# State-space tokenizer: the 256th power multiplies the readout, not the Krylov columns, and one product per head reads both halves

**Trace summary.** The page is one execution under the profiler, slowest core; times in us unless marked ns, Lnnn a source line. Parts: engine busy times, 40 slices in busy tenths (PEclk is TensorE's granted clock), DMA queues, the critical chain, the costliest instruction groups (busy, mean ns, idle before and its releaser), DMA issues.

```text
span 3073.6 us, 72887 instructions
## 1 busy us (share of the span) xinstructions
PE 2934.1 (95%) x31876; PEld 2718.9 (88%) x31876; DVE 1581.2 (51%) x3207; ACT 858.7 (28%) x1655; POOL 177.7 (6%) x139
## 2 busy tenths in 40 slices
PE   7999996999998799999999999999999999999999
PEld 6798784676766799999999999999999999999999
DVE  5655644777776654444444444444444444444443
ACT  3544441333332322222222222222222222222222
POOL 1011001222222000000000000000000000000000
PEclk9999997999999899999999999999999999999999
DMA  1201102222222400000000000000000000000000
GB/s 56 62 15 49 49 7 77 57 68 71 67 71 63 140 27 7 13 18 19 7 13 18 19 7 13 19 19 7 13 19 19 7 13 19 19 7 13 19 13 7
DMA packets 41574, 93.87 MB, mean 31 GB/s; under 512 B 4785, under 2 KB 5681, under 8 KB 40273
## 3 DMA queue, kind: packets, MB, share of 16 engines
q1 hardware_dynamic: 41297, 89.47, 10.2%
HBM read 64.02 MB, written 25.43 MB: 29 GB/s over the span
## 4 chain that ended last, share of the span: by engine, by line
PE 64%; DVE 2%; issue 1%; ACT 0%; DMA 0%; SPq 0%; POOL 0%; DVEq 0%; POOLq 0%
PE ps_ffn L1542 21%; PE ps_ffn L1543 20%; PE ps_ffn L1544 20%; DVE f_rest_lo L1388 1%; PE ps_ffn L1651 1%; PE ps_ffn L1601 0%; PE ps_ffn L1641 0%; PE ps_ffn L1614 0%; PE ps_ffn L1613 0%; PE ps_ffn L1612 0%; DVE f_y L1475 0%; ACT f_y_hi L1329 0%; DVE f_gate L1468 0%; DVE f_y_lo L1477 0%; DMA f_select<-in_select 0%
## 5 line engine op out<-in xcount | busy, mean ns | idle before, releaser
L1542 PE MATMUL ps_ffn<-f_x_hi,arena 128*128 128x208 f16 x1600 | 405.7, 254 | 36.2 <-issue 35.7
L1544 PE MATMUL ps_ffn<-f_x_hi,arena 128*128 128x208 f16 x1600 | 405.8, 254 | 0.0
L1543 PE MATMUL ps_ffn<-f_x_lo,arena 128*128 128x208 f16 x1600 | 405.7, 254 | 0.0
L1329 ACT ACTIVATE f_y_hi<-f_y 128x416 f16<-128x416 f32 x280 | 153.9, 550 | 669.8 <-DVE f_y L1475 669.8
L1542 PE MATMUL ps_ffn<-f_am_hi,arena 128*128 128x208 f16 x1280 | 324.2, 253 | 0.9 <-DVE f_am_lo L1461 0.9
L1543 PE MATMUL ps_ffn<-f_am_lo,arena 128*128 128x208 f16 x1280 | 324.1, 253 | 0.0
L1544 PE MATMUL ps_ffn<-f_am_hi,arena 128*128 128x208 f16 x1280 | 324.1, 253 | 0.0
L1475 DVE SCALAR_TENSOR_TENSOR f_y<-ps_ffn,f_gate 128x416 f32<-128x416 f32 x280 | 165.5, 591 | 301.3 <-PE ps_ffn L1544 238.7
L1468 DVE TENSOR_TENSOR f_gate<-f_gate,f_weight 128x416 f32<-128x416 f32 x280 | 164.8, 588 | 257.5 <-ACT f_gate L1326 254.3
L1542 PE MATMUL ps_ffn<-f_sum_hi,f_rest_hi 128*128 128x208 f16 x1120 | 283.1, 253 | 0.0
L1544 PE MATMUL ps_ffn<-f_sum_hi,f_rest_lo 128*128 128x208 f16 x1120 | 282.9, 253 | 0.0
(11 more groups left out here) (247 smaller groups left out, 7069.4 us busy)
## 6 DMA issues: line engine op xcount, KB each, us to landing
f_stage<-in_w_ffn SPq DMA_DIRECT2D x20, 448.0 KB, 4.4
f_rows<-mixed SPq DMA_DIRECT2D x20, 416.0 KB
f_resid<-mixed SPq DMA_DIRECT2D x20, 416.0 KB
out<-f_resid SPq DMA_DIRECT2D x20, 416.0 KB
b_stage<-in_w_ffn SPq DMA_DIRECT2D x16, 513.0 KB, 3.6
tokens<-arena SPq DMA_DIRECT2D x16, 512.0 KB, 5.2
b_rows<-tokens SPq DMA_DIRECT2D x16, 512.0 KB, 4.0
resid<-tokens SPq DMA_DIRECT2D x32, 256.0 KB, 2.7
```

Source lines behind the costliest of these rows:

```text
L1329: cp(y_hi[:, par, slot], src, ACT.Copy).then_inc(S["yhi"], 1)
L1542: mm(out_ap, hi, x, start=start, stop=False, skip_group_check=skip)
L1543: mm(out_ap, hi, xl, start=False, stop=False, skip_group_check=skip)
L1544: return mm(out_ap, lo, x, start=False, stop=stop, skip_group_check=skip)
```

**Starting point.**

| what | value |
|---|---|
| median of 3 runs (lowest, highest) | 3074.85 us (3074.2, 3075.35) |
| the profiled execution's own time | 3075.4 us |
| its span | 3073.6 us, 72,887 instructions |
| granted TensorE clock, mean | 0.986 |
| TensorE matmul busy | 2934.1 us (95%) |
| VectorE busy | 1581.2 us (51%) |
| ScalarE busy | 858.7 us (28%) |
| GpSimd busy | 177.7 us (6%) |

**Task.**

```python
H, N, L = 64, 64, 512                       # heads, complex state size, sequence length
dA = solve(I - dt/2 * A, I + dt/2 * A)      # complex 64x64 per head, real form 128x128
dB = dt * solve(I - dt/2 * A, B)
x, A_ = dB[..., None], dA                   # the Krylov columns dB, dA dB, dA^2 dB, ...
while x.shape[-1] < L:
    x = concatenate([x, einsum('hnm,hml->hnl', A_, x)], axis=-1)
    A_ = A_ @ A_
k = einsum('chn,hnl->chl', C, x).real       # C: 64 readout channels per head
```

**Change tried.** With y the first 256 Krylov columns, the readout of the second half is C (A^256 y). The new kernel computes (C A^256) y: a round `project` multiplies the 256th power, as it comes out of the squaring, by the 64 readout columns of each head, and the result is put beside the readout. One round `read` then has 128 stationary columns (both readouts) over 256 moving columns per head. The last transposition, the last doubling and the second read round are gone. The Krylov buffer has 256 columns a head, `rows` has 128 partitions of 256 columns, and the four stores of a set all leave after the one read round, with rows of 1 KB where they had 2 KB. The steps for the next set's norms move one level earlier, its Newton start behind the last squaring.

```diff
--- before.py
+++ after.py
@@ -49,11 +49,12 @@
         inv32 = sb("inv32", [P, SET, P], F32)
         corr32 = sb("corr32", [P, SET, P], F32)
 
-        wide = sb("wide", [P, SET, P + L], F32)
-        power, krylov = wide[:, :, 0:P], wide[:, :, P:P + L]
+        HALF = L // 2
+        wide = sb("wide", [P, SET, P + HALF], F32)
+        power, krylov = wide[:, :, 0:P], wide[:, :, P:P + HALF]
         power_t = arena[:, 0:SET * P].rearrange("p (h m) -> p h m", m=P)
-        read_t = sb("read_t", [P, SET, CHANNELS], F32)
-        rows = arena[0:CHANNELS, SET * P:SET * (P + L)].rearrange("p (h l) -> p h l", l=L)
+        read_t = sb("read_t", [P, SET, 2 * CHANNELS], F32)
+        rows = arena[:, SET * P:SET * (P + HALF)].rearrange("p (h l) -> p h l", l=HALF)
         attn_stage = sb("attn_stage", [P, 4, 512], F32)
         attn_hi, attn_lo = attn_pair
         half_dt = sb("half_dt", [P, H], F32)
@@ -105,13 +106,13 @@
         rounds += [("transpose", -1), ("seed", 0)]
         for k in range(LEVELS - 1):
             rounds += [("square", k), ("transpose", k)]
-        rounds += [("last_double", LEVELS - 1), ("read", 0), ("read", 1)]
+        rounds[-1:] = [("project", 0), ("read", 0)]
         R = len(rounds)
         SPLITS = (3, 4, 5, 6)
 
 
-        SUMS, FORMS = (2, 3, 4, 5), (3, 4, 5, 6)
-        TURN_ROWS, SPREAD_ROWS, SUM_COLUMNS = LEVELS - 4, LEVELS - 3, LEVELS - 2
+        SUMS, FORMS = (1, 2, 3, 4), (2, 3, 4, 5)
+        TURN_ROWS, SPREAD_ROWS, SUM_COLUMNS = LEVELS - 5, LEVELS - 4, LEVELS - 3
         BACK_READ = rounds.index(("corr32", EXACT - 1))
         NORM_BANK = 2 * CHAINS - 1
         NORM_STEPS = 2 + CHAINS
@@ -171,11 +172,10 @@
                 n = 1 << k
                 return [(chain2(power, g), pairs(g, 0, P), 1.0),
                         (chain2(krylov[:, :, n:2 * n], g), pairs(g, P, P + n), 1.0)]
-            if kind == "last_double":
-                n = 1 << k
-                return [(krylov[:, CH * g + 2 * m:CH * g + 2 * m + 2, n:2 * n],
-                         bank(g, m).rearrange("p (h l) -> p h l", h=2), 1.0) for m in range(2)]
-            return [(rows[:, CH * g + 2 * k + m, :], bank(g, m)[0:CHANNELS], 1.0) for m in range(2)]
+            if kind == "project":
+                return [(read_t[:, CH * g:CH * g + CH, CHANNELS:2 * CHANNELS], bank4(g, 0, CHANNELS), 1.0)]
+            return [(rows[:, CH * g + 2 * m:CH * g + 2 * m + 2, :],
+                     bank(g, m).rearrange("p (h l) -> p h l", h=2), 1.0) for m in range(2)]
 
         with nc.Block() as block:
 
@@ -187,18 +187,18 @@
                 for dst, src in ((eye32, eye32_d), (eye16, eye16_d), (two_eye, two_eye_d),
                                  (half_eye, half_eye_d), (ones16, ones16_d), (ones32, ones32_d)):
                     sp.dma_start(dst[:], src).then_inc(s_const, 16)
-                sp.dma_start(read_t[:], readout[:, 0:SET, :]).then_inc(s_read, 16)
+                sp.dma_start(read_t[:, :, 0:CHANNELS], readout[:, 0:SET, :]).then_inc(s_read, 16)
 
                 sp.dma_start(attn_stage[:], attn_w[0]).then_inc(s_attn, 16)
 
                 def store(i):
-                    for k in range(2):
-                        sp.wait_ge(s_act, i * (2 * R) + 2 * (R - 1 + k))
-                        sp.wait_ge(s_vec, i * (2 * R) + 2 * (R - 1 + k))
+                    sp.wait_ge(s_act, i * (2 * R) + 2 * R)
+                    sp.wait_ge(s_vec, i * (2 * R) + 2 * R)
+                    for e in range(2):
                         for m in range(2):
-                            sp.dma_start(tokens[:, bass.ds(i * SET, SET), :]
-                                         .rearrange("c (g h) l -> c g h l", h=CH)[:, :, 2 * k + m],
-                                         rows.rearrange("c (g h) l -> c g h l", h=CH)[:, :, 2 * k + m]).then_inc(s_stored, 16)
+                            some = slice(m * SET // 2, (m + 1) * SET // 2)
+                            sp.dma_start(tokens[:, bass.ds(i * SET, SET), e * HALF:(e + 1) * HALF][:, some],
+                                         rows[e * CHANNELS:(e + 1) * CHANNELS, some]).then_inc(s_stored, 16)
 
                 with sp.Fori(0, SETS - 1) as i:
                     sp.wait_ge(s_rawfree, i + 1)
@@ -208,7 +208,7 @@
                     sp.dma_start(attn_stage[:], attn_w[bass.ds(i + 1, 1)].rearrange("a p k d -> p (a k) d")).then_inc(s_attn, 16)
                     store(i)
 
-                    sp.dma_start(read_t[:], readout[:, bass.ds((i + 1) * SET, SET), :]).then_inc(s_read, 16)
+                    sp.dma_start(read_t[:, :, 0:CHANNELS], readout[:, bass.ds((i + 1) * SET, SET), :]).then_inc(s_read, 16)
                 store(SETS - 1)
                 sp.wait_ge(s_stored, 64 * SETS)
 
@@ -338,7 +338,8 @@
                                 column_norms(i + 1, (g - 1, g))
                         if s == BACK_READ:
                             dve.wait_ge(s_read, i * 16 + 16)
-                            nc.vector.tensor_scalar(read_t[64:P], read_t[64:P], -1.0, None, ALU.mult).then_inc(s_neg, 1)
+                            nc.vector.tensor_scalar(read_t[64:P, :, 0:CHANNELS], read_t[64:P, :, 0:CHANNELS], -1.0, None,
+                                                    ALU.mult).then_inc(s_neg, 1)
                         if not nxt:
                             continue
                         if kind == "square" and k in SUMS:
@@ -347,7 +348,7 @@
                             row_maxima(i + 1)
                         if (kind, k) == ("transpose", SPREAD_ROWS):
                             row_norms(i + 1)
-                        if kind == "last_double":
+                        if (kind, k) == ("square", LEVELS - 2):
                             newton_start(i + 1)
 
                 dve.wait_ge(s_raw, 16)
@@ -383,7 +384,7 @@
                 def one_set(i, first, nxt):
                     pe.wait_ge(s_start, i + 1)
                     for s, (kind, k) in enumerate(rounds):
-                        if (kind, k) == ("read", 0):
+                        if kind == "project":
                             pe.wait_ge(s_neg, i + 1)
                         for g in range(CHAINS):
                             if s:
@@ -397,7 +398,7 @@
                                 pe.wait_ge(s_bcast, i + 2)
                             if nxt and (kind, k, g) == ("square", SPREAD_ROWS + 1, CHAINS - 1):
                                 pe.wait_ge(s_rnorm, i + 2)
-                            if nxt and kind == "last_double":
+                            if nxt and (kind, k) == ("square", SUM_COLUMNS + 1):
                                 pe.wait_ge(s_cmax, i * CHAINS + (CHAINS + g + 1))
                             hs = range(CH * g, CH * g + CH)
                             if kind in ("corr16", "corr32"):
@@ -429,16 +430,14 @@
                                 for j, h in enumerate(hs):
                                     last = mm(pairs(g, 0, P + n)[:, j // 2, j % 2], power_t[:, h], wide[:, h, 0:P + n],
                                               start=True, stop=True)
-                            elif kind == "last_double":
-                                n = 1 << k
+                            elif kind == "project":
                                 for j, h in enumerate(hs):
-                                    last = mm(bank(g, j // 2)[:, (j % 2) * n:(j % 2 + 1) * n], power_t[:, h],
-                                              krylov[:, h, 0:n], start=True, stop=True)
+                                    last = mm(bank4(g, 0, CHANNELS)[:, j], power[:, h], read_t[:, h, 0:CHANNELS],
+                                              start=True, stop=True)
                             else:
-                                for m in range(2):
-                                    h = CH * g + 2 * k + m
-                                    last = mm(bank(g, m)[0:CHANNELS], read_t[:, h], krylov[:, h, :], start=True,
-                                              stop=True)
+                                for j, h in enumerate(hs):
+                                    last = mm(bank(g, j // 2)[:, (j % 2) * HALF:(j % 2 + 1) * HALF], read_t[:, h],
+                                              krylov[:, h], start=True, stop=True)
                             last.then_inc(s_pe, 1)
                             if nxt and (kind, k) == ("transpose", SUM_COLUMNS):
                                 sum_columns(i + 1, g)
```

**After the run.** Change in run time: -1.2%.

The changed kernel takes 3038.77 us (median of 4 runs, 3037.56 to 3040.1) against 3075.1 us before (now the median of 4 runs): ratio 0.9882, 95% interval 0.9865 to 0.9899, or 36.3 us less. The profiled execution has a span of 3037.4 us (3073.6 before) and took 3039.27 us by its own clock.

What follows compares the result with a forecast made beforehand. TensorE was taken to set the pace in the closing rounds, with the tokenizer's end on the path. Gains of 34 us (three sets) and 12 us (last set), less 4 us for stores, made 42 us less: 3033 us, range 3027 to 3040.

Steps and rivals of the forecast that it cites:

- the sum: Whole kernel: three sets with a successor gain 34 us together, the last set 12, the stores give back 4: 42 us less.
- The price of the new rounds: Closing rounds of a set on TensorE: read 7.1 us, projection near 3.5 us, together 10.6 us against 24.1 us before.
- The gain of the tokenizer: Tokenizer's closing rounds: 11.3 us less in each of three sets with a successor, 12 us in the last, all on the path.
- the Newton start of the next set: VectorE, ahead of the projection's copies: takes up to 1 us off the gain of each set with a successor.
- The way to a slower kernel that was feared: Norm steps make TensorE wait between squarings, lower clock: some 20 us more in three sets, near 3093 us; slower: chance 0.015.
- the column sums: TensorE, sets with a successor: four times 0.38 us, moved one level up and not saved, 1.5 us off the gain.
- The wait for the stores: Last set's stores before the attention: all four leave after the last copy, in pieces half as long; 2 to 6 us more.
- the tacit one: Attention and expert stage, behind the tokenizer: the prediction has no term for them, so no change in their time.

**Why the prediction was right on the time, and where its steps missed.**

**Main cause: the closing rounds of a set became shorter on TensorE, which sets the tokenizer's end.** The tokenizer works through its 64 heads in four sets. One set went from 30.9 us to 17.6 us between the start of its last squaring and the end of its reads, and the tokenizer's last read product moved from 463.05 us to 411.00 us, 52.05 us earlier. That is more than the whole gain of 36.3 us; the difference was given back later, 5.23 us in the wait for the last stores, 0.5 us in the attention and 10.1 us in the expert stage.

**That the time came out inside the range is partly luck.** The prediction was 3033 us, from 42 us less. It missed 6.05 us of gain in the tokenizer and 10.1 us of loss in the expert stage, and the two partly cancel. Had the tokenizer gained only the 46 us of the sum and the rest been as measured, the kernel would have taken 3044.8 us, above the range of 3027 to 3040 us.

**The price of the new rounds was right.** The sum took 7.1 us for the new read, which multiplies 128 stationary columns by 256 moving ones per head, and 3.5 us for the projection, the new round that multiplies the power by the readout. They took 7.13 and 3.68 us. What is saved is moving columns: the last doubling and the second half of the moving columns are gone, and the second readout rides in the free half of the array. This was shown by taking it back. With each head's read as two products of 64 stationary columns into the same partitions (which leaves one readout out), the read round took 14.03 us a set, what the old round of 13.95 us took, and the attention began at 456.5 us in place of 424.8 us. With the same two products in different halves of the partitions it took 7.13 us, as the single wide product. So the halves of the array work side by side whether one instruction fills them or two. The Trainium skill says this in "TensorE: Matmul & The Clock Gate", Part 3, "Packing small matmuls — row/col tiling": small products with different column tiles run concurrently, and the tile follows from where the output starts in PSUM. The two measured stretches agree.

**The gain of the tokenizer was put too low**: three times 11.3 us and once 12 us, 46 us in all, where it was 52.05 us. From the third squaring of set 0 to that of set 3 the kernel before took 328.64 us and the changed one 289.79 us, or 12.95 us less per set; the last set gave 12.35 us and the start 0.85 us. Half of the error lies in the changed rounds: from the third squaring to the end of the reads the first three sets gained 12.2 us each and the last 12.35 us. For each of the three the sum had 12.0 and took 0.7 off for the Newton start of the next set, which now stands on VectorE ahead of the projection's copies; it does delay them, but TensorE had other heads' reads to do. The other 3.0 us lie between the sets and ahead of the first, in the Newton rounds and the first two squarings, whose products on TensorE the change left as they were; why they differ wasn't separated.

**The way to a slower kernel that was feared did not come about.** It was that the norm steps, one level earlier, make TensorE wait between squarings and fall to the lower clock, for some 20 us in each of three sets. From the third to the last squaring of set 0 TensorE took 30.06 us before and 31.13 us in the changed kernel, busy all the time at a granted clock of 1.00 in both; the 1.07 us more go with the column sums that moved there, for which the sum had 1.5.

**The wait for the stores was sized about right**: 4 us more expected, 5.23 us found (8.61 to 13.84 us). The reason given had two parts, all four stores leaving late and pieces half as long. With two stores issued earlier, in pieces of the same size, the wait was 8.85 us, so the size is not the cause. That edit also let the stores take the two halves of the partitions in turns, so that it is the late issue or the order, and most of what came back, 3.1 of 5.0 us, lies ahead of the end of the last issue. That kernel as a whole took 3037.98 us, no faster, as its tokenizer ended 4.5 us later.

**The step that failed is the tacit one: that nothing behind the tokenizer changes.** The expert stage runs the same instructions and took 2081.9 us instead of 2071.8 us: 5.0 us of it are longer waits of TensorE at the loop's 17 jumps back (2.39 us on average, 2.10 before), and 5.3 us are longer busy time of the same 22640 products. The cause is where its loop lies in TensorE's program, which the change shortened ahead of it. With 48 transpositions of a constant added in a place where TensorE is idle, the changed kernel took 3029.09 us instead of 3038.77 us, and the expert stage 2072.1 us. With two stores issued earlier and TensorE's program unchanged, the stage stayed at 2081.2 us and its waits at 40.2 us (40.7 in the changed kernel). The same 48 in the kernel before made it 3134.11 us instead of 3074.91 us; 100 of them in the changed kernel made it 3096.05 us. In these slow ones TensorE stands still a second time after every jump back of the loop, 17 times in each, after 13 and after 11 products.

That place follows from counting. The trace shows two instructions to a transposition or a 16-bit product, a weight load and the product. With 13 products and one weight load behind the jump, the supply ends 27 instructions behind the loop's head. The kernel with 100 transpositions had been worked out, before it ran, to lie four instructions nearer to the same point, which makes 11 products, and 11 were found. The kernel with each read as two narrow products in different halves had 15 products and a weight load, 31 instructions. The count agrees: it has 48 32-bit products more than the changed kernel in its program, 192 instructions, and the one with 100 transpositions has 200 more, eight nearer, which is four products. With 24 transpositions, 48 instructions, added to the two narrow products (and the outputs in the same partitions) the head was past the point, the second waits vanished, and the expert stage went from 2107.9 to 2067.7 us. So in these runs more code was slower or faster only by where the loop's head fell. The Trainium skill has this in "Runtime: NRT & Kernel Launch", "Instruction fetch mechanics": instructions come in blocks, sequentially ahead, and a taken branch whose target isn't at hand must fetch it first. The waits at the jump and at a fixed count behind it agree; the block's size was not measured here.

Such a wait can cost twice, since the granted clock may fall after it. In the kernel before with 48 transpositions the waits grew by 29.7 us and the busy time of unchanged products by 27.6 us; with each read as two narrow products in different halves, the waits were 25.2 us above those of the kernel before and the busy time only 11.2 us.

What stays open: why the changed kernel, which has one wait per jump like the kernel before, waits 2.39 us each time and not 2.10 us. The 48 transpositions bring it back to 2.12 us (36.0 us over 17), and in the kernel with two narrow products into the same partitions and 24 transpositions it was 1.96 us (33.4 over 17), so it goes with the program's length; by what step wasn't shown.

**What to carry to other kernels.**

Move a factor to the side of a product where it has fewer columns, and fill the stationary side to 128: here the second readout added nothing to the read's 7.13 us, making it cost 3.68 us, and four closing rounds became two. When the code ahead of a loop grows or shrinks, look at the waits on "issue" at the loop's first products before and after: a kernel whose loop jumps back 17 times moved by 67 us here (3029.09 to 3096.05 us, in sessions in which the kernel before took 3074.91 and 3071.39 us) through instructions that did no work on the path. Compare stage by stage, since a gain in one can hide such a loss in another.

**What the runs showed of the hardware.**

- Two 32-bit products of 64 stationary and 256 moving columns ran side by side when their outputs lay in different halves of the partitions: 64 records in 7.13 us against 14.03 us in the same half.
- At a jump back of the expert loop TensorE waited 1.8 to 2.7 us, and where few instructions were left up to a fixed point in the program (11, 13 or 15 products) it waited a second time, 1.3 to 2.2 us.
- After such a standstill of some 2 us the granted clock was at times 0.66 or 0.72 over the next 5 us: 0.66 after 6 of 17 jumps in the changed kernel, after 2 of 17 before.
- Issuing one of the 512 KB stores took 606 ns at the median before and 1208 ns in the changed kernel; with the two halves of the partitions taken in turns and two stores earlier it was 623 ns, in pieces of the same size as in the changed kernel.
